# Softmax division in turned blocks on VectorE, and attention operands filled on chip, in a four-layer kernel

**Profiler page.** The page is one execution under the profiler, slowest core; times in us unless marked ns, Lnnn a source line. Parts: engine busy times, 40 slices in busy tenths (PEclk is TensorE's granted clock), DMA queues, the critical chain, the costliest instruction groups (busy, mean ns, idle before and its releaser), DMA issues. The chain is left out here.

```text
span 1061.6 us, 13672 instructions; the slowest of 8 cores (1051.9 to 1061.6 us)
## 1 busy us (share of the span) xinstructions
PE 882.1 (83%) x4624; PEld 651.4 (61%) x4624; DVE 597.9 (56%) x1097; ACT 456.4 (43%) x941; POOL 434.4 (41%) x437
## 2 busy tenths in 40 slices
PE   4989978984788989899999999997846688776487
PEld 3866645664566768687777777775635455544257
DVE  4475545345638395867768494935462644541643
ACT  3244435552344544546464635453430333454132
POOL 1144545551565554654656464632021312243310
PEclk9899989996889999999999999998968988997765
DMA  6543433213272433243332323410047444531010
GB/s 136 165 131 106 125 101 120 90 50 99 74 135 73 100 74 94 54 107 71 90 89 75 88 69 88 88 52 0 1 109 219 132 128 153 165 109 42 20 26 10
DMA packets 50692, 97.00 MB, mean 91 GB/s; under 512 B 7552, under 2 KB 8320, under 8 KB 50528
## 3 DMA queue, kind: packets, MB, share of 16 engines
q1 hardware_dynamic: 45872, 83.30, 29.3%
q10 hardware_dynamic: 4752, 12.85, 4.7%
HBM read 82.03 MB, written 17.10 MB: 93 GB/s over the span
## 5 line engine op out<-in xcount | busy, mean ns | idle before, releaser
L2262 POOL TENSOR_TENSOR ret_wl<-mix_pieces,ret_wh 128x512 fp32r<-128x512 f32 x116 | 150.2, 1317 | 83.8 <-ACT ret_wh L2155 83.6
L2336 DVE SCALAR_TENSOR_TENSOR ret_dec<-ret_rows,mix_lw,ret_limit 128x128 f32<-128x128 f32 x128 | 101.8, 855 | 15.1 <-DMA ret_rows<-decay_rows 14.7
L94 PE MATMUL banks<-xnT_high,ret_wh 128*128 128x512 f32 x196 | 87.9, 448 | 5.9 <-DVE ret_wl L1752 4.1
L1548 DVE TENSOR_REDUCE l_mcol<-banks 128x2 fp32r<-128x1024 f32 (+1 forms) x64 | 50.1, 816 | 69.0 <-PE banks L1320 68.9
L2155 ACT ACTIVATE ret_wh<-mix_pieces 128x512 fp32r<-128x512 f32 x116 | 68.7, 623 | 44.1 <-PE banks L96 20.6
L96 PE MATMUL banks<-xnT_high,ret_wl 128*128 128x512 f32 x196 | 79.5, 406 | 0.0
L95 PE MATMUL banks<-xnT_low,ret_wh 128*128 128x512 f32 x196 | 79.5, 406 | 0.0
L94 PE MATMUL banks<-ret_wh,ret_yh 128*128 128x512 f32 x128 | 53.9, 421 | 25.3 <-DVE ret_yl L2371 25.3
L1450 ACT ACTIVATE l_probs<-banks 128x1024 f32<-128x1024 f32 (+1 forms) x48 | 42.0, 881 | 72.1 <-PE banks L1337 71.9
L2276 POOL TENSOR_TENSOR ret_qT<-ret_rope_a,ret_rope_b 128x512 f32<-128x512 f32 x32 | 42.6, 1331 | 70.1 <-DVE ret_rope_b L2352 54.6
L769 ACT ACTIVATE l_probs<-banks 128x1024 f32<-128x1024 f32 (+1 forms) x48 | 41.9, 879 | 62.6 <-PE banks L641 62.6
(11 more groups left out here) (348 smaller groups left out, 2301.5 us busy)
## 6 DMA issues: line engine op xcount, KB each, us to landing
mix_pieces<-in_l_gw SPq DMA_DIRECT2D x36, 256.0 KB
l_qp<-l_q SPq DMA_DIRECT2D x32, 256.0 KB, 3.6
mix_pieces<-in_l_q SPq DMA_DIRECT2D x32, 256.0 KB
mix_pieces<-in_l_wo SPq DMA_DIRECT2D x32, 256.0 KB
ret_rows<-decay_rows SPq DMA_DIRECT2D x32, 256.0 KB, 5.2
mix_we_raw<-in_l_we ACTq DMA_DIRECT2D x14, 512.0 KB, 5.1
l_q<-l_qh SPq DMA_DIRECT2D x16, 256.0 KB
l_head_parts<-l_parts SPq DMA_DIRECT2D x16, 256.0 KB, 2.5
```

The lines of the kernel that those rows point to most:

```text
L94: pe.matmul(out, lh, rh, start=(start and c == 0), stop=False)
L1548: last = dve.reduce_max(mcol[:, m % 2, i:2 * NT:NT], ps[:, b:b + 2, off:off + size], AX.X)
L2262: pool.tensor_tensor(low_part, w[:, i % RING, :], f32(high_part), ALU.subtract).then_inc(w_low, 1)
L2336: last = dve.scalar_tensor_tensor(out=dec[:, s % 2, h, :], in0=rows[:, s % ROWS, h, :], scalar=lw[:, t, c:c + 1], in1=limit[:, :], op0=ALU ...
```

**Starting point.**

- time, median of 3 runs: 1062.75 us (1058.94 to 1066.57)
- the profiled execution's own time: 1063.44 us
- its span on the slowest core: 1061.6 us
- TensorE matmul, weight load: 882.1 us (83%), 651.4 us (61%)
- VectorE, ScalarE, GpSimd: 597.9 (56%), 456.4 (43%), 434.4 us (41%)
- granted TensorE clock of the cores: 0.905 to 0.916
- layer 0's pair loop and end: about 57 to 245 us of the span
- layer 2: about 786 to 994 us of the span

**Computes.**

```python
# layer 0 (multi-query: one key and value head of 16 columns for all 32 query heads)
q = (x @ wq).reshape(B, T, 32, 16); k = x @ wk; v = x @ wv
probs = softmax(where(causal, q k^T / 4, -inf))
s = (probs @ v).reshape(B, T, 512) @ wo
g = silu(mean of the 2 chosen of 8 experts, each relu(x @ W_e + b_e))
# layer 2 (32 heads, each with its own keys and values, all with bias)
s = (softmax(where(causal, q k^T / 4, -inf)) @ v) @ Wo.T + bo
g = silu(x @ weight.T + bias + low-rank adapter of the sequence)
x = x + s * g
```

**Patch.** The round trip of the values' bank through memory goes. VectorE turns the bank in blocks of 32x32 into memory on chip, where a head's token has its denominator beside its numerators, takes a reciprocal of 128x16, multiplies, and after two quads of heads turns the group back; the rows of the output weights are reordered to fit. Masking is done after each round instead of after three. In layer 2 the pads are no longer stored or fetched: GpSimd fills the operand buffers once, four fetches of 48 rows take the place of two of 64, and row scores are taken over those 48 rows. The fourth value product and the adapter product move ahead of layer 2's loop, the projections of the later groups and the stores of their results one pair forward, the dense products and the output weights earlier, and the output products of both layers are put in another order. The tails of ScalarE and VectorE are reordered; layer 0's copy of half the gate becomes a factor in the gate.

```diff
 # both layers, VectorE (new)
+            def turn_values(quad):
+                dve.wait_ge(pv_done, quad + 1)
+                if quad >= 1:
+                    dve.wait_ge(pv_weighed, quad)
+                dve.transpose(turned[:, :, :].rearrange("p b n -> p (b n)"), ps[:, PV_BANK, :]).then_inc(pv_turned, 1)
+            def weigh(quad):
+                dve.wait_ge(pv_turned, quad + 1)
+                dve.reciprocal(inverse[:, :], turned[:, :, E]).then_inc(inverted, 1)
+                dve.wait_ge(inverted, quad + 1)
+                half_of = quad % 2 * E
+                dve.tensor_tensor(weighed[:, :, half_of:half_of + E], turned[:, :, 0:E],
+                                  inverse[:, :].unsqueeze(2).broadcast_to([P, NT * 4, E]), ALU.mult).then_inc(pv_weighed, 1)
+            def turn_back(g):
+                dve.wait_ge(pv_weighed, 2 * g + 2)
+                if g >= 1:
+                    dve.wait_ge(o_low, g)
+                dve.transpose(o[:, :], weighed[:, :, :].rearrange("p b n -> p (b n)")).then_inc(normed, 1)
...
+                    if r == 2 and turn_at(n) is not None:
+                        turn_values(turn_at(n))
                     if n + LEAD < NP:
                         maxima(n + LEAD, r)
...
+                    if r == 2 and turn_at(n) is not None:
+                        weigh(turn_at(n))
+                    if r == 0 and norm_at(n) is not None:
+                        turn_back(norm_at(n))
 # both layers, ScalarE
-            def keep_parts(quad):
-                act.wait_ge(pv_done, quad + 1)
...
-                act.activation(parts[:, quad % 2, :], ps[:, PV_BANK, :], ACT.Copy).then_inc(parts_kept, 1)
-            def invert(g):
-                act.wait_ge(parts_in, 32 * (g + 1))
...
-                act.activation(inverse[:, :], den[:, :], ACT.Ln).then_inc(ln_done, 1)
-                act.wait_ge(ln_done, g + 1)
-                act.activation(inverse[:, :], inverse[:, :], ACT.Exp, scale=-1.0).then_inc(inverted, 1)
-            act.preload_act_table_set("natural_log_exp_and_others")
+            act.preload_act_table_set("exp_and_others")
 # both layers, GpSimd and TensorE: masks by round
-            def select(m):
-                pool.wait_ge(exp_done, 3 * m + 3)
+            def select(m, r):
+                pool.wait_ge(exp_done, 3 * m + r + 1)
...
-                    pe.wait_ge(selected, 2 * quad + 2)
+                r = (0, 1, 1, 2)[j]
+                if j != 2:
+                    pe.wait_ge(selected, 3 * (2 * quad + 1) + r + 1)
...
-                        pe.wait_ge(parts_kept, quad)
+                        pe.wait_ge(pv_turned, quad)
 # layer 0: output products and the end of VectorE
-            for t, c in OUT_ORDER:
+            for t in range(NT):
+                for c in range(KC):
...
+                if i == LATE + 1:
+                    turn_values(NQ - 1)
+                    weigh(NQ - 1)
+                    turn_back(G - 1)
+                if i == LATE + 2:
+                    dve.wait_ge(o_high, G)
+                    dve.tensor_tensor(ol[:, G - 1, :], o[:, :], f32(oh[:, G - 1, :]), ALU.subtract).then_inc(o_low, 1)
+                    silu(0)
+            silu(1)
+            silu(2)
+            gate(0)
+            silu(3)
+            for t in range(1, NT):
+                gate(t)
 # layer 2: operands
-                sp.wait_ge(q_stored[g], 64)
-                sp.dma_start(f32(qp[:, m % QS, :]), q_d[g, 2 * p:2 * p + 2]).then_inc(q_in[m % QS], 16)
+                sp.wait_ge(q_stored[g], 48)
+                for h in range(2):
+                    sp.dma_start(f32(qp[64 * h:64 * h + FILLED, m % QS, :]), q_d[g, 2 * p + h]).then_inc(q_in[m % QS], 16)
...
+            pool.memset(f32(qp[:, :, :]), 0.0).then_inc(padded, 1)
+            pool.memset(f32(kp[:, :, :]), -1.0).then_inc(padded, 1)
...
-                if n in (0, 4, 8):
-                    store_group(n // 4 + 1)
+                if n in (-1, 3, 7):
+                    store_group((n + 1) // 4 + 1)
 # layer 2: what runs beside the pairs
-    PAIR_USES = {0: ("v", 3), 1: ("q", 1), 2: ("k", 1), 4: ("z", 0), 6: ("d", 0), 7: ("q", 2), 8: ("k", 2), 10: ("d", 1),
-                 13: ("q", 3), 14: ("k", 3), 17: ("d", 2), 20: ("d", 3)}
-    CHUNK_AT = {4: 5, 6: 6, 8: 7, 10: 8, 43: 9, 45: 10, 47: 11, 49: 12}
+    PAIR_USES = {0: ("q", 1), 1: ("k", 1), 4: ("d", 0), 6: ("q", 2), 7: ("k", 2), 9: ("d", 1), 11: ("d", 2),
+                 12: ("q", 3), 13: ("k", 3), 16: ("d", 3)}
+    LOAD_AT = {0: (5, 6, 7, 8), 12: (9,), 14: (10,), 16: (11,), 18: (12,)}
+    CHUNK_AT = {3: 5, 4: 6, 5: 7, 6: 8, 34: 9, 36: 10, 38: 11, 40: 12}
...
             for t in range(3):
                 value_product(t)
+            pe.wait_ge(q_low, 1)
+            value_product(3)
+            pe.wait_ge(k_low, 1)
+            adapter_product()
 # layer 2: the end
+    OUT_BEFORE = [(0, 0), (0, 1)]
+    OUT_AFTER = [(0, 2), (1, 0), (1, 1), (1, 2), (0, 3), (1, 3)] + [(t, c) for t in (2, 3) for c in range(KC)]
...
+            for t, c in OUT_BEFORE:
+                out_product(t, c)
             for quad, j in values_at(NP):
                 values(quad, j)
-            for t, c in OUT_ORDER:
+            for t, c in OUT_AFTER:
+                out_product(t, c)
...
```

More of the change, by code:

```diff
@@ L252, in load, with gate_x @@
         sp.dma_start(self.w[:, :, :, :], self.ins["l2_wqk"][0]).then_inc(self.w_in, 16)
-def gate_x(core, dve, t, silu, mixed, chain, x_done):
-    chain(dve.tensor_tensor(silu, silu, mixed, ALU.mult))
+def gate_x(core, dve, t, silu, mixed, chain, x_done, scale=1.0):
+    chain(dve.scalar_tensor_tensor(out=silu, in0=silu, scalar=scale, in1=mixed, op0=ALU.mult, op1=ALU.mult))
     dve.tensor_tensor(core.x[:, t, :], core.x[:, t, :], silu, ALU.add).then_inc(x_done, 1)
@@ L341, in mix_and_experts @@
         maskr = st.sb("maskr", [P, 2, 2, P], F32R)
-        inverse = st.sb("inverse", [P, T])
+        turned = st.sb("turned", [P, NT * 4, 32])
+        weighed = st.sb("weighed", [P, NT * 4, 32])
+        inverse = st.sb("inverse", [P, NT * 4])
         o = st.sb("o", [P, T])
         oh, ol = st.sb("oh", [P, KC, T], F32R), st.sb("ol", [P, KC, T], F32R)
-        num, den, parts = st.sb("numerators", [P, T]), st.sb("denominators", [P, T]), st.sb("parts", [P, 2, T])
         minus = st.sb("minus", [P, 1])
@@ L374, in mix_and_experts @@
         cols_scored, exp_done, selected = st.sem("cols_scored"), st.sem("exp_done"), st.sem("selected")
[L375 to L378, removed]
+        pv_done, pv_turned, inverted, pv_weighed = (st.sem("pv_done"), st.sem("pv_turned"), st.sem("inverted"),
+                                                    st.sem("pv_weighed"))
+        normed, o_high, o_low = st.sem("normed"), st.sem("o_high"), st.sem("o_low")
         step, share_done = st.sem("step"), st.sem("share_done")
@@ L405, in values_at, with turn_at @@
             return [(quad, j) for j in (range(4) if quad == NQ - 1 else ((0, 1), (2, 3))[n % 2])]
-        def parts_at(n):
-            return (n - 4) // 2 if n % 2 == 0 and n >= 4 else None
+        def turn_at(n):
+            return (n - 3) // 2 if n % 2 and n >= 3 else None
         def norm_at(n):
-            return (n - 8) // 4 if n % 4 == 0 and n >= 8 else None
+            return (n - 6) // 4 if n % 4 == 2 and n >= 6 else None
         tile_of, after_query, queried = {}, {}, None
@@ L500, in _ @@
                     store_queries(q_product_at(n))
[L501 to L515, removed]
         @block.gpsimd
@@ L530, in add_tile @@
                     pool.tensor_tensor(f[:, t, :], f[:, t, :], acted[:, i % 2, :], ALU.add).then_inc(summed, 1)
-            def select(m):
-                pool.wait_ge(exp_done, 3 * m + 3)
[L535 to L538, removed]
+            def select(m, r):
+                pool.wait_ge(exp_done, 3 * m + r + 1)
+                both = probs[:, m % PS, :, :]
+                if r == 1:
+                    for h in range(2):
+                        places = both[:, h, 512:1024].rearrange("p (b n) -> p b n", n=P)[:, 0:4:3, :]
                         last = pool.affine_select(places, places, [[0, 2], [1, P]], ALU.is_ge, 0.0, base=0,
                                                   channel_multiplier=-1)
+                else:
+                    places = both[:, :, 0:P] if r == 0 else both[:, :, 1024:1024 + P]
+                    last = pool.affine_select(places, places, [[0, 2], [1, P]], ALU.is_ge, 0.0, base=0,
+                                              channel_multiplier=-1)
                 last.then_inc(selected, 1)
             def norm(g):
[L544 to L547, removed]
                 pool.wait_ge(normed, g + 1)
@@ L569, in _ @@
                         low_piece(split_at(n))
-                    if r == 2 and n >= 0:
-                        select(n)
+                    if n >= 0:
+                        select(n, r)
             add_tile(LATE - 1)
-            norm(norm_at(NP))
```

(159 more changed lines are left out.)

166 lines of the change are left out of this document (52 added, 114 removed).

**Forecast.** TensorE has most of the work, and time is lost where it stands still. Terms of 15 + 31 = 46 us gave 1017 us, taken as 1019 because other waits would replace some; range 1004 to 1037 us.

**Effect.** Faster: a run takes 3.7% less time than it did.

The changed kernel takes 1023.7 us (median of 4 runs, 1022.91 to 1024.35) against 1062.7 us: ratio 0.963, 95% interval 0.960 to 0.967. The forecast was 1019 us, 1004 to 1037.

What follows compares the result with a forecast made beforehand.

Steps and rivals of the forecast that it cites:

- Layer 0's loop: Layer 0's pair loop: TensorE's 6.56 us stop behind ScalarE goes, 6 us; earlier release of the value bank may give 3 us.
- Layer 0's end: After layer 0's output products: finished tile by tile, three of VectorE's four gates run under the products, 6 us.
- Layer 2's filled start: Layer 2's opening: fourth value product and adapter product fill TensorE's 8.4 us wait and leave the loop, 6 us.
- Masks by round: Layer 2: masking by round and earlier weight pieces against TensorE's 7.2 us wait for masked probabilities, 5 us.
- The changes of group: Layer 2: TensorE waits 8.3 us for operands there; queries and keys made and stored a pair sooner, 5 us.
- Layer 2's end: Last values to last statistics: new chain near 4 us, about 13 us instead of 29, a gain of 15 us.
- The way to slower: Turns are dear: 3.4 us per 512 columns, 24 some 80 us before the maxima, about 1080 us; slower 0.03.

**Why the total came out near the forecast, and which steps did not.**

**The main cause.** Most of the gain comes from taking away the round trip of the attention values through memory, and ScalarE's part in it. The kernel before with nothing but the division moved to VectorE ran in 1041.1 us, ratio 0.981 (0.973 to 0.988); its median core took 1026.8 us, against 1057.3 us before and 1015.2 us with the whole change: 30.5 of 42.1 us. Layer 0 lost 16.9 of 22.1 us by it and layer 2 14.2 of 23.6 us. So this one part gives half of the gain by the ratio of whole times (20.6 of 39 us), and some seven tenths by the median core and by the two layers. In the kernel before, ScalarE stood for the fetch in the middle of layer 0's loop and again at layer 2's end:

```profile
143.56 0.63 ACT L782 ACTIVATE l_inverse<-l_denominators 128x512 f32<-128x512 f32 x1 [9.74 <-DMA l_numerators<-l_head_parts]
...
974.27 0.63 ACT L1465 ACTIVATE l_inverse<-l_denominators 128x512 f32<-128x512 f32 x1 [8.27 <-DMA l_numerators<-l_head_parts]
```

How the cost divides between the traffic and ScalarE's copies and reciprocals is not shown beyond what follows.

**Layer 0's loop: mechanism right, term too small.** The forecast was 6 us for one stop of TensorE behind ScalarE's wait for a fetch, and 3 us for the earlier release of the bank that holds the values. The loop fell from 162.0 to 147.5 us, and to 147.7 us with the division alone. With the reciprocals of the first two groups two pairs later and the round trip kept, the layer took 4.3 us less: TensorE's stop went, but 3 us of waits for the row maxima's store came in its place, and ScalarE's copies of the bank still held TensorE for 5.3 us. The rest of the 14.3 us that the division alone took from the loop, some 10 us, came with ScalarE out of the way, where the forecast had 3 us. Masks by round, which had no term in layer 0, are worth about 2 us there: with the masks of a pair made after its third round again the layer took 227.0 us, not 224.8.

**Layer 0's end: size right, reason wrong.** The forecast was 6 us, from output products finished tile by tile. The end did fall from 28.4 to 22.8 us, but with the old order of the products put back the layer took only 0.5 us more (its end 24.1 us on the slowest core). In the kernel before, ScalarE made the tanh only after the last group's reciprocal and a table load of 1.28 us:

```profile
231.89 0.63 ACT L845 ACTIVATE l_probs<-mixed 128x512 f32<-128x512 f32 x1
...
236.81 0.68 DVE L257 TENSOR_TENSOR l_probs<-l_probs,banks 128x512 f32<-128x512 f32 x1
```

So all four silu ran first, the last from 236.20 us, and the first gate at 236.81 us, though the first tile's products had ended at 232.4 us. With the division alone moved, which also took the table load away, the end was 25.7 us. The other 2.9 us came with the tanh made earlier, silu and gates interleaved and the new order of the products; with the tanh early, gates start under the products in either order. The early tanh itself was not undone in a run; that it is the cause is read from the traces.

**Layer 2's filled start: missed.** The forecast was 6 us because TensorE stood still for 8.4 us at the layer's start, until the first pair of heads had been fetched. The fourth value product and the adapter product now fill the wait. Put back into the loop, they made the layer 0.3 us longer, which its scatter of some 2 us does not tell from nothing, and the loop took 139.8 us with 4.5 us more matmul time in it, against 140.2 us. So the loop isn't bound by TensorE's work, as this term had it. In the changed kernel the column scores wait 17.7 us for the row maxima and their store, 5.4 us before; 9.7 us of them come in three stops right behind the stores of a group, which SyncE issues in front of the maxima's store. VectorE, which makes the maxima, has 31 us more work in all, not the some 20 us that the forecast had.

**Masks by round: missed.** The forecast was 5 us for masks made after each round and GpSimd's weight pieces made earlier, together. TensorE's wait of 7.2 us for masked values did go, but with the masks after the third round again the time was 1023.3 us, as good as the same, and layer 2 was no longer, though a wait of 5.6 us for masks came back. What the earlier weight pieces gave was not run alone.

**The changes of group: partly.** Queries and keys made and stored a pair sooner were to give 5 us. TensorE's waits there fell from 8.3 to 4.5 us, by 3.8 us, while the waits for the maxima's store behind those stores grew from 3.7 to 9.7 us; this part was not run alone. Layer 2's loop as a whole lost 10.5 us where the three terms (filled start, changes of group, masks) were 16 us: 4.5 us of the 10.5 came by the division, which the forecast had not counted there. How the other 6 us divide among earlier stores, smaller fetches and earlier weight pieces stays open.

**Layer 2's end: mechanism right, term too large.** The forecast was 13 us where 29 us stood, which the sum took as a gain of 15 us, though 29 less 13 is 16. It became 17.9 us (29.1 before), a gain of 11.2 us. The new chain (two turns, reciprocal, product, high and low part) was put at 4 us; from the last values to the last low part it took 6.8 us, as the first turn waited 2.4 us behind the silu and the low part took 1.45 us, and TensorE stood still 3.9 us for it. With the silu moved behind the turns the chain did take 3.6 us, but the whole end 19.1 us, with the gates held by GpSimd's bias work at 2.9 us a tile; that work, which stood on the path before the change too, the forecast left out. The round trip had made it late, since tanh, silu, bias and gates all came behind it, and in front of the tanh a table load of 1.28 us, which is gone.

**The way to slower did not come.** The case that turns are dear was worked out from four turns of 32 columns in 0.84 us, 3.4 us for 512 columns. A turn of 512 columns took 0.70 to 0.72 us. With 0.20 us for one of 32 columns, that makes an estimate of 1.06 ns a column and 0.17 us for each operation: the small turns were mostly this fixed part. The Trainium skill, "Vector Engine (DVE) Microarchitecture Reference", section 3.8 The reshape front-end and per-opcode configuration, says that the turn is pipelined to sustain one element per cycle per lane; the trace agrees, as a turn costs what another operation on 128x512 costs here (0.69 us).

Layer 0 gave 22 us where 15 were forecast, layer 2 24 us where 31 were. The errors cancelled almost fully in the sum (45.7 us, 46 forecast), which is luck. The whole time fell by only 39 us: the last layer, whose code is the same, took 1.4 us more on the median core, and the rest of the difference stays open.

**What to carry to other kernels.**

A round trip through memory is to be priced by the engine that waits for it in program order (here 9.7 and 8.3 us at single stops of ScalarE), and by all work placed behind that wait; look for what stands behind it (here exponentials, tanh, bias, gates). A wait of an engine is worth its length only if that engine sets the pace afterwards: move the filling work back, and see whether the loop grows. When several waits of like size share a loop, taking one away tends to bring out the next, so price a change by the length of the loop and not by the sum of its waits.

**What the runs showed of the hardware.**

VectorE's silu on two operands on chip took 0.69 us where GpSimd was idle (layer 0 of the kernel before), and 1.77 and 1.79 us in the two of the four at the changed layer 2's end that ran wholly beside GpSimd's bias work; this had not been counted. The Trainium skill, "SBUF — State Buffer", section Who interferes with whom, says that a VectorE instruction with two operands in that memory contends with a GpSimd instruction that reads it; these durations agree. Fills of 128x2048 by GpSimd took 1.8 us each in layer 2's start, off the path.
